# Expert tiles of 2 x 64 rows on the two column halves of TensorE, with the tokens stationary in every layer

**Profiler page.** The page is one execution under the profiler, slowest core; times in us unless marked ns, Lnnn a source line. Parts: engine busy times, 40 slices in busy tenths (PEclk is TensorE's granted clock), DMA queues, the critical chain, the costliest instruction groups (busy, mean ns, idle before and its releaser), DMA issues.

```text
span 1075.3 us, 27350 instructions
## 1 busy us (share of the span) xinstructions
PE 983.5 (91%) x8138; PEld 953.9 (89%) x8138; DVE 877.5 (82%) x1873; ACT 609.2 (57%) x1417; POOL 304.8 (28%) x259
## 2 busy tenths in 40 slices
PE   5897888616999999999999999999999999999994
PEld 4776777516999999999999999999999999999994
DVE  3686676754999989999899988999889998899964
ACT  1121121106777667776677766777677766777642
POOL 3347777560011221112221221111211212212122
PEclk9787787557999999999999999999999999999998
DMA  8777778656100010000010566300010000000000
GB/s 323 273 272 274 261 269 302 238 165 211 52 14 10 10 12 10 12 10 10 10 14 10 185 204 213 100 10 10 10 12 12 10 10 11 11 12 10 7 9 8
DMA packets 57076, 96.96 MB, mean 90 GB/s; under 512 B 9240, under 2 KB 38136, under 8 KB 57048
## 3 DMA queue, kind: packets, MB, share of 16 engines
q1 hardware_dynamic: 42296, 88.20, 24.1%
q0 software_dynamic: 14752, 8.44, 5.8%
HBM read 269.43 MB, written 35.97 MB: 284 GB/s over the span
## 4 chain that ended last, share of the span: by engine, by line
PE 78%; POOL 10%; issue 6%; DVE 4%; DMA 1%; ACT 1%; SPq 0%; POOLq 0%; DVEq 0%
PE bank L895 49%; PE bank L907 24%; POOL routed L549 6%; PE bank L339 1%; DVE xn L604 1%; PE bank L327 1%; POOL y L511 1%; PE bank L325 1%; POOL hb L527 1%; PE bank L884 1%; POOL rstd L534 1%; POOL rstd L518 1%; DVE feat_mid L1297 0%; DMA xs<-x 0%; POOL wnorm L505 0%
## 5 line engine op out<-in xcount | busy, mean ns | idle before, releaser
L895 PE MATMUL bank<-feat_in,wb 128*128 128x128 f32 x4752 | 544.1, 276 | 2.4 <-DVE feat_in L1257 2.4
L895 PEld LDWEIGHTS bank<-feat_in,wb 128*128 128x128 f32 x4752 | 538.6, 193 | 2.7 <-DVE feat_in L1257 2.7
L907 PE MATMUL bank<-wb,feat_mid 128*128 128x128 f32 x2376 | 277.9, 276 | 7.2 <-DVE feat_mid L1303 7.2
L907 PEld LDWEIGHTS bank<-wb,feat_mid 128*128 128x128 f32 x2376 | 272.0, 193 | 7.8 <-DVE feat_mid L1303 7.8
L1093 POOL DMA_INDIRECT out<-ye,tag x66 | 122.9, 1863 | 490.4 <-ACT ye L1021 459.0
L994 ACT ACTIVATE g<-bank 128x256 f32<-128x256 f32 x66 | 25.3, 384 | 233.5 <-PE bank L895 233.5
L1297 DVE SCALAR_TENSOR_TENSOR feat_mid<-u_mid,p_mid 128x256 f32<-128x256 f32 x264 | 94.5, 421 | 2.3
L1101 POOL DMA_DIRECT2D tag<-routed x66 | 37.3, 565 | 180.6 <-DMA out<-ye,tag 168.2
L962 ACT ACTIVATE dist_mid<-u_mid 128x256 f32<-128x256 f32 x264 | 87.4, 404 | 1.4 <-DVE u_mid L1265 1.4
L1283 DVE TENSOR_TENSOR a_mid<-a_mid,m_mid 128x1024 f32<-128x1024 f32 x66 | 80.7, 1223 | 1.0 <-ACT a_mid L1012 1.0
L1291 DVE SCALAR_TENSOR_TENSOR p_mid<-a_mid,z_mid 128x1024 f32<-128x1024 f32 x66 | 80.7, 1222 | 0.1
(11 more groups left out here) (127 smaller groups left out, 1077.7 us busy)
## 6 DMA issues: line engine op xcount, KB each, us to landing
wb<-w_scaled SPq DMA_DIRECT2D x396, 512.0 KB
wst<-wraw SPq DMA_DIRECT2D x48, 576.0 KB, 7.1
wb<-wbase SPq DMA_DIRECT2D x396, 64.0 KB
w_scaled<-wst SPq DMA_DIRECT2D x48, 512.0 KB, 5.6
xr<-routed SPq DMA_DIRECT2D x66, 64.0 KB, 1.8
xs<-x SPq DMA_DIRECT2D x8, 250.0 KB, 5.0
out<-h SPq DMA_DIRECT2D x8, 234.0 KB
tag<-routed POOLq DMA_DIRECT2D x66, 1.0 KB, 2.0
```

What stands on the lines that cost most here:

```text
L895: mm = pe.matmul(hid_ps[p][k // 2][:, k % 2, :], wb[k][:, c, :], feat_in[p][:, c, :], start=(c == 0), stop=(c == KC - 1))
L907: mm = pe.matmul(y_ps[p], feat_mid[p][:, c, f, :], wb[4 + f][:, c, :], start=(f == 0 and c == 0), stop=(f == 1 and c == KC - 1))
```

**Old kernel.**

- median of 3 runs: 1080.11 us
- lowest, highest: 1076.9, 1085.25 us
- profiled execution, its own time: 1076.98 us
- its span: 1075.3 us
- PE busy: 983.5 us (91%)
- VectorE (DVE) busy: 877.5 us (82%)
- ScalarE (ACT) busy: 609.2 us (57%)
- GpSimd (POOL) busy: 304.8 us (28%)
- PE on the chain that ended last: 78%

**Computes.**

```python
def kan_linear(x, base_w, spline_w, scaler, grid):
    base = jax.nn.silu(x) @ base_w.T
    sb = b_splines(x, grid)
    spline = jnp.einsum('nic,oic->no', sb, spline_w * scaler[..., None])
    return base + spline

def expert_ffn(x, b1, s1, c1, b2, s2, c2, b3, s3, c3, gh, gf):
    h1 = kan_linear(x, b1, s1, c1, gh)      # 128 -> 256
    h2 = kan_linear(x, b2, s2, c2, gh)      # 128 -> 256
    return kan_linear(h1 * h2, b3, s3, c3, gf)   # 256 -> 128
...
logits = xt @ gate_w.T
topw, sel = jax.lax.top_k(logits, TOP_K)
topw = jax.nn.softmax(topw)
for i in range(NUM_EXPERTS):
    ey = expert_ffn(xt, ...)
    gi = jnp.sum(jnp.where(sel == i, topw, 0.0), axis=-1)
    out = out + gi[:, None] * ey
```

**Modification.** Rows of an expert are padded to 64 and not to 128: 124 blocks of 64 rows, walked as two streams of 62. A tile now holds one block of each stream, each with its own expert, and both have weights of their own in SBUF. All layers have the tokens stationary, 64 columns of each stream, and the weights moving; stream 0 writes PSUM partitions 0 to 63, stream 1 partitions 64 to 127. The two first layers give 512 outputs in one matmul, tokens on partitions, so the product u_tok is turned by two transposes of TensorE, and ScalarE copies the result out of PSUM. TensorE's step is now: last layer of t-3, turning of x of t+2, turning of the product of t-1, first layers of t. ScalarE's step has turn and start_in of t+2 ahead of start_mid of t-1. VectorE's step keeps its order. SyncE loads the tags, three DMAs a tile, and a tile's rows are added by two indirect DMAs, one behind the other. Weights are stored as six units per expert, the scalers are loaded once per expert, and the loops of the first part are unrolled.

```diff
+BS = TS // 2
+NBL = (TOK * TOPK + NE * (BS - 1)) // BS
+NT = NBL // 2
+SPARE = (NBL - -(-TOK * TOPK // BS)) * BS
+REG = TOK + BS
 RW = D + 2
 NSTEP = NG + 2
-NWB = NE * NBLK
...
+        wi = [sb(f"wi{h}", [D, KC, HID]) for h in range(2)]
+        wm = [sb(f"wm{h}", [D, 2, NB, D]) for h in range(2)]
+        wmb = [sb(f"wmb{h}", [D, 2, D]) for h in range(2)]
...
-        g2 = sb("g2", [D, 2, TS])
+        g2 = sb("g2", [TS, FF])
+        u_tok = [sb(f"u_tok{p}", [TS, FF]) for p in range(2)]
...
-        hid_ps = [[bank[2 * p + i][:, 0:2 * TS].rearrange("p (k n) -> p k n", k=2) for i in range(2)]
-                  for p in range(2)]
+        hid_ps = [bank[p][:, 0:HID] for p in range(2)]
+        uT_ps = [bank[2 + p][:, 0:2 * TS].rearrange("p (k n) -> p k n", k=2) for p in range(2)]
         y_ps = [bank[4 + p][:, 0:D] for p in range(2)]
         xT_ps = [bank[6 + p][:, 0:TS] for p in range(2)]
...
             def load_rows(t, p):
                 if due(t - 1):
                     sp.wait_ge(s["xT_done"], t - 1)
-                r = sp.value_load(tile_row[0:1, bass.ds(t, 1)], min_val=0, max_val=NE * REG)
-                sp.dma_start(xr[p][:], routed[bass.ds(r, TS), 0:D]).then_inc(row_loaded[p], 16)
-
-            def load_block(k, blk, new):
-
-                for src, dst in ((w_scaled, wb[k][:, 0:NB]), (wbase, wb[k][:, NB:KC])):
...
+            def load_tags(t, p):
+
+                if due(t - 1):
+                    sp.wait_ge(s["out_added"], 32 * (t - 1))
+                for h in range(2):
+                    r = sp.value_load(tile_row[0:1, at(h, t)], min_val=0, max_val=NE * REG + SPARE - BS)
+                    sp.dma_start(tag[p][h * BS:(h + 1) * BS], routed[bass.ds(r, BS), D:RW]
+                                 ).then_inc(tag_loaded[p], 16)
+                    if h == 1:
+                        sp.dma_start(id_b[p][:], routed[bass.ds(r, BS), D:RW]).then_inc(tag_loaded[p], 16)
...
+                which = [tile_info(h, t) for h in range(2)]
+                for k in range(5):
+                    sp.wait_ge(s["hidden_done"], 5 * (t - 1) + k + 1)
+                    for h in range(2):
+                        load_in(h, k, *which[h])
...
+            def turn_mid(t, p):
+                pe.wait_ge(s["u_tok_ready"], t + 1)
+                if due(t - 1):
+                    pe.wait_ge(s["th_mid_ready"], t - 1)
+                for f in range(2):
+                    mm = pe.transpose(uT_ps[p][:, f], u_tok[p][:, f * D:(f + 1) * D], const("ident"))
+                mm.then_inc(s["uT_done"], 1)
+
             def hidden(t, p):
 
                 pe.wait_ge(s["feat_in_ready"], t + 1)
                 pe.wait_ge(s["silu_in_ready"], t + 1)
                 if due(t - 1):
-                    pe.wait_ge(s["u_mid_ready"], t - 1)
-                for k in range(4):
-                    pe.wait_ge(blk_loaded[k], 32 * (t + 1))
-                    for c in range(KC):
-                        mm = pe.matmul(hid_ps[p][k // 2][:, k % 2, :], wb[k][:, c, :], feat_in[p][:, c, :],
+                    pe.wait_ge(s["u_tok_ready"], t - 1)
+                for c in range(KC):
+                    if c % 2 == 0:
+                        pe.wait_ge(in_loaded[0][c // 2], 16 * (t + 1))
+                        pe.wait_ge(in_loaded[1][c // 2], 16 * (t + 1))
+                    for h in range(2):
+                        o = slice(h * BS, (h + 1) * BS)
+                        mm = pe.matmul(hid_ps[p][o], feat_in[p][:, c, o], wi[h][:, c, :],
                                        start=(c == 0), stop=(c == KC - 1))
-                    mm.then_inc(s["hidden_done"], 1)
+                    if c % 2 == 1 or c == KC - 1:
+                        mm.then_inc(s["hidden_done"], 1)
 
             def last_layer(t, p):
...
+                    pe.wait_ge(mid_loaded[0][f], 16 * (f + 1) * (t + 1))
+                    pe.wait_ge(mid_loaded[1][f], 16 * (f + 1) * (t + 1))
+                    for c in range(NB):
+                        for h in range(2):
+                            o = slice(h * BS, (h + 1) * BS)
+                            mm = pe.matmul(y_ps[p][o], feat_mid[p][:, c, f, o], wm[h][:, f, c, :],
+                                           start=(f == 0 and c == 0), stop=False)
+                    if f == 0:
+                        mm.then_inc(s["half_used"], 1)
+                for f in range(2):
+                    for h in range(2):
+                        o = slice(h * BS, (h + 1) * BS)
+                        mm = pe.matmul(y_ps[p][o], feat_mid[p][:, NB, f, o], wmb[h][:, f, :],
+                                       start=False, stop=(f == 1))
+                mm.then_inc(s["half_used"], 1)
+
+            def tile_step(t, p, more=True):
                 if due(t - 2):
                     last_layer(t - 3, 1 - p)
+                if more:
+                    turn_x(t + 2, p)
+                if due(t):
+                    turn_mid(t - 1, 1 - p)
                 hidden(t, p)
 
             turn_x(0, 0)
@@ -921,17 +1009,18 @@
...
             def start_mid(t, p):
-                act.wait_ge(s["u_mid_ready"], t + 1)
+                act.wait_ge(s["uT_done"], t + 1)
                 if due(t):
                     act.wait_ge(s["m_mid_ready"], t)
-                distances(u_mid[p], dist_mid).then_inc(s["dist_mid_ready"], 1)
+                distances(uT_ps[p], dist_mid).then_inc(s["dist_mid_ready"], 1)
+                if due(t - 1):
+                    act.wait_ge(s["left_mid_ready"], t - 1)
+                nc.scalar.activation(u_mid[p][:], uT_ps[p], ACT.Copy).then_inc(s["u_mid_ready"], 1)
                 if due(t):
                     act.wait_ge(s["silu_mid_ready"], t)
-                nc.scalar.activation(th_mid[:], u_mid[p][:], ACT.Tanh).then_inc(s["th_mid_ready"], 1)
+                nc.scalar.activation(th_mid[:], uT_ps[p], ACT.Tanh).then_inc(s["th_mid_ready"], 1)
                 act.wait_ge(s["dist_mid_ready"], t + 1)
                 nc.scalar.activation(dist_mid[:], dist_mid[:], ACT.Abs, bias=-2.0
...
                     half_of_h2(t - 1, 1 - p)
                 if due(t - 1):
                     squares_mid(t - 2)
+                if not isinstance(t, int) or t + 2 < NT:
+                    turn(t + 2, p)
+                    start_in(t + 2, p)
                 if due(t):
                     start_mid(t - 1, 1 - p)
                 if not isinstance(t, int) or t + 2 < NT:
-                    turn(t + 2, p)
-                    start_in(t + 2, p)
                     squares_in(t + 2)
                 if due(t - 2):
                     gated(t - 3, 1 - p)
...
             def add(t, p):
 
                 pool.wait_ge(s["ye_ready"], t + 1)
+                pool.wait_ge(tag_loaded[p], nth(t, p, 3))
                 if due(t):
-                    pool.wait_ge(s["out_added"], 16 * t)
+                    pool.wait_ge(s["out_added"], 32 * t)
 
                 pool.sem_inc(s["pool_goes_on"], 1)
-                pool.indirect_dma_start(out, bass.IndirectOffsetOnAxis(tag[p][:, 1:2].bitcast(I32), 0),
-                                        ye[p][:], None, compute_op=ALU.add).then_inc(s["out_added"], 16)
-
-            def load_tags(t, p):
-                r = pool.value_load(tile_row[0:1, bass.ds(t, 1)], min_val=0, max_val=NE * REG)
-                if due(t - 1):
-                    pool.wait_ge(s["out_added"], 16 * (t - 1))
+                pool.indirect_dma_start(out, bass.IndirectOffsetOnAxis(tag[p][0:BS, 1:2].bitcast(I32), 0),
+                                        ye[p][0:BS], None, compute_op=ALU.add).then_inc(s["out_added"], 16)
+                pool.wait_ge(s["out_added"], 32 * t + 16)
                 pool.sem_inc(s["pool_goes_on"], 1)
-                pool.dma_start(tag[p][:], routed[bass.ds(r, TS), D:RW]).then_inc(tag_loaded[p], 16)
-
-            for i in range(2):
-                pool.wait_ge(rows_sent[i], nth(NG - 2 + i, i, GB * TOPK))
-            pool.wait_ge(s["pad_sent"], 16 * NE)
-            pool.wait_ge(s["tables_ready"], 1)
...
                 dve.wait_ge(s["g2_ready"], t + 1)
                 if due(t - 1):
-                    dve.wait_ge(s["left_mid_ready"], t - 1)
-                nc.vector.tensor_tensor(u_mid[p][:], hid_ps[p][0], g2[:], ALU.mult
-                                        ).then_inc(s["u_mid_ready"], 1)
+                    dve.wait_ge(s["uT_done"], t - 1)
+                nc.vector.tensor_tensor(u_tok[p][:], hid_ps[p][:, 0:FF], g2[:], ALU.mult
+                                        ).then_inc(s["u_tok_ready"], 1)
 
             def silu_mid(t, p):
                 dve.wait_ge(s["th_mid_ready"], t + 1)
+                dve.wait_ge(s["u_mid_ready"], t + 1)
                 if due(t - 1):
                     dve.wait_ge(s["half_used"], 2 * (t - 1))
                 silu(th_mid[:], u_mid[p][:], feat_mid[p][:, NB]).then_inc(s["silu_mid_ready"], 1)
```

More of the change, by code:

```diff
@@ L22 @@
 KC = NB + 1
-NBLK = 6
-BLK = NB * D
-RAW = BLK + D
+HID = 2 * FF
+NU = 6
+UNIT = NB * D
```

(140 more changed lines are left out.)

188 lines of the change are left out of this document (94 added, 94 removed).

**Estimate beforehand.** The prediction took a one-tile loop of last layer, turning, ScalarE and VectorE to bound the kernel: 15.1 us plus 0.2 is 15.3; 62 x 15.3 = 949, plus 277 outside the tiles, is 1226 us, range 1155 to 1340.

**Outcome.** Run time went up by 31.7%.

The changed kernel takes 1423.65 us (median of 4 runs, 1419.55 to 1424.25), beside 1079.07 before: a ratio of 1.317, with a 95% interval of 1.311 to 1.323. It is slower, as forecast, but by 345 us where 147 were forecast.

What follows compares the result with a forecast made beforehand.

Steps and rivals of the forecast that it cites:

- loop over three engines: Expert part: last layer, turning, ScalarE and VectorE follow one another within one tile, 15.1 us, or 15.3 with 0.2 added.
- Two serial scatters a tile and the weight loads fit beside that.: Expert part: both scatters and the weight loads were taken to fit beside the 15.3 us tile, adding no time.
- Outside the tiles: Time of the kernel outside the expert tiles: about 277 us of the 1080, kept unchanged in the forecast.
- The column halves overlap: Both layers on TensorE: halves running at the same time cost 12.3 us a tile; taking turns, 24.3, nearly 1785 us.
- TensorE's own price: Rival in the expert part: TensorE paces at 12.3 us a tile, 1040 us; faster by over 1% had chance 0.12.
- imperfect overlap and clock: Expert tiles: halves not overlapping perfectly and TensorE's granted clock perhaps falling through gaps add 0.2 us a tile.

**Why the prediction was wrong.**

The prediction said 1226 us, in a range from 1155 to 1340: slower, because the new order closes a loop over three engines. The kernel took 1423.65 us. The direction was right; the main cause was another one: the queue of SyncE, the engine that issues the loads, took 17.8 us a tile.

**The main cause: SyncE's queue.** With two streams a tile needs 12 table reads, 16 conditional loads and five other loads from SyncE, at 0.65, 0.36 to 0.41 and 0.5 us. That is 17.8 us a tile in one queue, where the kernel before had five reads and 12 conditional loads in a tile of 12.1 us. TensorE stood idle for 213 us in all, 3.4 us a tile, ahead of the first layers, waiting for weight loads most of which moved nothing. With this queue made lighter (tags moved to GpSimd, half of the expert-table reads, three weight parts for five), the kernel took 1248.22 us: 175 of the 345 us lost. With four more reads a tile it took 1697.54 us (one run): 4.4 us a tile more, of which the reads are 2.6 and pauses of SyncE at the turn of its longer loop some 2. In the changed kernel itself SyncE waited for only 2.7 us between 600 and 900 us, where it had waited for 66 before.

**The same queue, a second limit.** The tags (each row's gate and output index) wait for the two serial scatters, the indirect DMAs that add an earlier tile's rows into the output, and stand ahead of the next weights. That makes a chain of two tiles, 36 us long, 18.0 us a tile. With fewer reads and loads but the tags in place the kernel still took 1371.69 us, and both scatters stood on the chain. With the tags behind the weights and SyncE's work unchanged it took 1406.78 us, and SyncE alone stood on the chain. Neither edit gives much alone, since the other limit is less than 1 us a tile away; both limits taken away at once give the 175 us. Moving the tags to GpSimd acts on both limits; that move alone was not run.

**The step that failed** was the prediction's last sentence on its loop: "Two serial scatters a tile and the weight loads fit beside that." They were put at nothing beside a loop of 15.3 us and not summed; they took 17.8 us of SyncE's queue, and 18.0 us as a chain through the scatters. The trace of the kernel before allowed a sum. Between 600 and 900 us SyncE waited for 66 of 300 us, so its own work was about 9.4 us a tile. The change adds seven reads at 0.6 us, four skipped loads at 0.36 and four other loads at 0.35, each as in that trace. That makes an estimated 16.4 us, already above the 15.3 of the loop. The changed kernel's own prices, 12 x 0.65 + 16 x 0.36 + 5 x 0.5, make 16.1 us before any bookkeeping of SyncE's loop.

**The loop that the prediction named was there, and was hidden.** The prediction said that a tile's last layer, the turning behind it, ScalarE's distances and tanh, and VectorE's features follow one another in a ring of 15.3 us, and so 1226 us for the kernel. With SyncE's queue lighter, the kernel took 15.2 us a tile and 1248.22 us, and the chain of waits held that loop and nothing else. That the tile agrees to 0.1 us is in part luck. At the upper clock the loop took 14.5 us (last layer and turning 4.4, ScalarE 4.3, VectorE 5.5, the last hand-over 0.3) where the prediction had 15.1; the lower clock, which had 0.2 with the overlap, cost some 0.7. Outside the tiles the kernel took 305 us, where the prediction took over 277. With x turned ahead of the last layer and the product turned in its middle, 1248.22 fell to 1086.61 us. The same reorder without the lighter queue gave only 1423.65 to 1405.16 us. So the loop was a further limit, worth 162 us once the queue was out of the way, and the two make up 337 of the 345 us.

**The column halves overlap, as assumed.** The prediction's sum took it that the two halves of TensorE's columns work at the same time. One tile's first layers are 36 records of 512 moving columns. They take 7.9 us at full clock; one half behind the other they would take 36 x 4 x 0.1116 = 16.1 us, by the 111.6 ns that a record of 128 columns took before. So the stationary loads of one half and the matmuls of the other don't get in each other's way. The page "TensorE: Matmul & The Clock Gate" of the Trainium skill, section "Part 3: Packing small matmuls", says that matmuls in different column groups of the array run at once; the trace agrees, 16.1 / 7.9 = 2.0 for two halves.

**TensorE's own price was nearly right, and it was no gain.** Forecast were 12.3 us a tile for TensorE's own work, 1040 us for the kernel if nothing else bound; measured, with SyncE's queue lighter and TensorE reordered, 12.6 us and 1086.61 us, 0.67% over the kernel before. The prediction's figure is missed by 47 us: some 18 in the tiles, and the rest outside them, 305 us for 277. Against the kernel before, four tiles fewer save 4 x 12.05 = 48 us. The other 62 cost 0.5 us more each, 33 us; the first starts 8 us later; and the stretch behind the last start of the first layers takes 46 us for 28. The saving is spent.

**The clock was priced too low.** The prediction gave 0.2 us a tile to imperfect overlap and clock. After a wait of 3.5 us the first pairs of records of the changed kernel's first layers follow each other by 0.85 us, the later ones by 0.43 us, which is the lower and the upper of TensorE's two clocks (1.2 and 2.4 GHz). In 15 of 17 tiles between 600 and 900 us these layers take 9.3 to 10.9 us, and in the other two 7.95. The granted clock in the stretch is 0.89, and with the wait gone, in the kernel with the lighter queue and the new order, it is 1.00. While SyncE's own work sets the pace, this costs nothing; in the loop it cost the 0.7 us a tile named above.

**What to carry to other kernels.**

Give the engine that issues DMAs a line in the budget, like any other: count its table reads, its conditional loads, those that are skipped too, and its address arithmetic per tile, and multiply by the intervals that its queue shows in the trace. Its waits tell how full it is: 66 us of 300 before, 2.7 after. It has no row in the table of busy times, and a second stream took its reads from 5 to 12 a tile. What waits for a late event (here the scatters) should not stand in one queue ahead of what the next tile needs; and where two limits lie close together, removing either shows almost nothing (here 17 and 52 us of 175), so both have to be tried together before one is cleared.

**What the runs showed of the hardware.**

- A load whose condition is false still costs SyncE 0.36 to 0.41 us of its queue, although its own record is 0.07 us long. From one table read to the next 0.65 us go by, of which the load itself is 0.27. The kernel before shows the same records, 0.07 and 0.27 us; what was new was their number.
- A queue that moves almost nothing can set the pace. The DMAs moved 7 to 8 GB/s in the stretch, yet SyncE had nothing to wait for except 2.7 of the 300 us, and moving the tags to GpSimd was part of an edit that gained 175 us. The Trainium skill's page "DMA: Bandwidth & Descriptors", section "Issuing engines are not separate DMA queues", says that issuing from several engines saves only the sequencer's time, usually small beside the DMA; here it was not small.
- With four more reads a tile in SyncE's loop, SyncE paused for 2.8 to 3.0 and 1.4 to 1.6 us at the turns of that loop, where the changed kernel, in its turns between 600 and 900 us, has pauses of some 0.2 us. The cause stays open.
- 36 records of 512 columns on two column halves took 7.9 us, with 36 stationary loads of 64 columns between them (137 ns each) wholly hidden.
